# Requests for the later inputs moved: transposed x behind the first loads, x one tile a step

## The chip, the cores and the metric

The kernel runs on one core of a Trainium2 chip. The metric is the time of one execution on the device in microseconds (us). Names of engines: PE is TensorE (PEld its weight loads), DVE is VectorE, ACT is ScalarE, POOL is GpSimd, SP is SyncE. SPq stands for SP's instructions that issue DMAs.

## The reference

x is 64 sequences of 32 tokens with 512 features, in float32. For each token the reference computes a linear layer W (512 x 512), the logits of 8 experts (Wr), to which 5.0 is added for the expert that the sequence's id names, and a mixture of the two best experts, each a LoRA of rank 16:

```python
base = einsum('btd,od->bto', x, W)
logits = einsum('btd,ed->bte', x, Wr) + one_hot(ids) * 5.0
topw, topi = top_k(logits, 2)
gates = sum(one_hot(topi) * softmax(topw)[..., None], axis=-2)
h = einsum('btd,erd->bter', x, A)
out = x + base + 2.0 * einsum('bter,bte,eor->bto', h, gates, B)
```

## The kernel before, in words

**Tiles.** The 2048 tokens are 16 tiles of 128. The features stand on the partitions for the products, so x is read twice: as `xT_sb` (transposed, 256 KB a tile, the input of the matmuls) and as `x_sb` (256 KB a tile, for the residual x in the output). Both have room for all tiles, so a load never waits for a buffer. Every float32 product is made of three, with an upper and a lower part of each operand: ACT writes the upper part of a tile of xT (`x_hi`, L271), POOL the lower one (`x_lo`, L232). There are four slots for x_hi, x_lo and the PSUM tiles.

**A step of PE** (`step(t, j)`, L548 and L552 are the lines of `lora` in it): the heads of tile t (L516, 12 matmuls of 392 columns: half of W's outputs, h of all experts, and the logits), then the lora matmuls of tile t - 3 (6 of 256 columns), then the other half of W's outputs, the base (12 of 256). The heads wait for x_hi and x_lo of the tile and for the slot to be read (`heads_read`, which `out_rest(t - 4)` of DVE sets), the base for `out_made`, set by `out_base(t - 4)`. The first two tiles are computed chunk by chunk while weights and inputs land; the steps begin with tile 3.

**The gates.** When the heads of a tile are done, DVE finds the two best experts (`best_two`), forms the gates (`gates`; L375 to L380) and writes gh, the gated h (`gated`, L388). The lora matmuls need gh transposed. For tiles 1 to 13 (`MOVED`) this goes through DRAM: DVE transposes 32 x 32 blocks (`in_blocks`, L351), SP stores them (`blocks_out`, L178, 64 KB), waits for the store to land (L181), and reads them back in another order (`ghT_in`, L182, 64 KB). ACT copies what lands into ghT_hi (L277), and DVE makes ghT_lo from it (L337). For the others PE transposes.

**Orders.** Every engine has one order of instructions, written out by hand. What matters here:

- ACT, in the loop over t: ghT_upper(t - 3), x_upper(t + 1), exponential(t).
- DVE, around the first steps: ... best_two(3), out_base(0), ghT_lower(1), gates(3), out_rest(1), gated(3), in_blocks(3), best_two(4), out_base(1), ghT_lower(2), gates(4), gated(4), in_blocks(4), and then the loop that begins with out_rest(2).
- SP: the first loads (weights, xT of tiles 0 to 5, b, x of tiles 0 to 5, with nothing between them), then for t in 1 to 13: blocks_out(t), a load in some of the steps, ghT_in(t), and from t = 3 the store of the output of tile t - 3 (L171, 256 KB) as soon as that is made. All these transfers go out on SP; only the first two loads of ACT don't.

**The loads in the loop** (L199 to L206): in even steps t = 2 to 10 the xT of two tiles (512 KB) is requested, tiles 6 and 7 in step 2, tiles 14 and 15 in step 10; in steps 3, 5 and 7 x of three, three and four tiles (`X_LOADS`; 768, 768 and 1024 KB). Each waits for the load before it on the same semaphore. ACT's x_upper(t) waits for `xT_group`, DVE's out_rest(t) for `x_group`.

Of the kernel before, what the change touches and what calls it, by code (L numbers as in the profile page):

```python
# [17 lines left out]
TILES = TOKENS // P  # L18
# [6 lines left out]
SLOTS = 4  # L25
BATCH = 3
SQUARE = 32
PAIRS = 6
X_LOADS = {3: (6, 3), 5: (9, 3), 7: (12, 4)}
LANG_BIAS = 5.0  # L30
SCALING = 2.0
WARM_UP = 7
# [6 lines left out]
MOVED = range(1, 14)  # L39
LAG = 3  # L40


def cond_resid_program(nc: bass.Bass, first: bass.AP, xT: bass.AP, x: bass.AP,
# [11 lines left out]
    with ctx:  # L55
# [6 lines left out]
        def sem(name):  # L62
            return ctx.enter_context(nc.semaphore(name))
# [4 lines left out]
        x_sb = sb("x_sb", [P, TILES, D])  # L68
# [35 lines left out]
        x_landed = sem("x_landed")  # L104
        xT_third = sem("xT_third")
        xT_group = sem("xT_group")
        x_first = [sem(f"x_first{i}") for i in range(2)]
        x_group = sem("x_group")
        wh_landed = sem("wh_landed")
        wb_landed = sem("wb_landed")  # L110
        wb1_landed = sem("wb1_landed")
# [53 lines left out]
        @block.sync  # L165
        def _(sp):
            def load(dst, src, t, n, landed):
                sp.dma_start(dst[:, bass.ds(t, n), :], src[:, bass.ds(t, n), :]).then_inc(landed, 16)

            def store(t, n):  # L170
                sp.dma_start(out[:, bass.ds(t, n), :], out_sb[:, bass.ds(t, n), :]).then_inc(out_stored, 16)  # L171

            def load_xT(t, n, landed):
                load(xT_sb, xT, t - len(FIRST), n, landed)

            def blocks_out(t):
                sp.wait_ge(blocks_made, t - MOVED[0] + 1)
                sp.dma_start(gh_blocks[t], blocks[t % SLOTS][:, :]).then_inc(blocks_stored, 16)  # L178

            def ghT_in(t):  # L180
                sp.wait_ge(blocks_stored, 16 * (t - MOVED[0] + 1))  # L181
                sp.dma_start(ghT[t % SLOTS][:, :].rearrange("p (i c) -> p i c", c=SQUARE),  # L182
                              gh_blocks[t].rearrange("(i r) (j c) -> (r j) i c", r=SQUARE,
                                                     c=SQUARE)).then_inc(ghT_landed[t % 2], 16)

            sp.dma_start(first_sb[:, 0, 0:FIRST_X + IDS], first[:, 0, 0:FIRST_X + IDS]).then_inc(x_landed, 16)
            sp.dma_start(w_sb[:, 0, base_cols], w[:, 0, base_cols]).then_inc(wb_landed, 16)
            sp.dma_start(w_sb[:, 1, base_cols], w[:, 1, base_cols]).then_inc(wb1_landed, 16)
            for k in range(2, KC):
                sp.dma_start(first_sb[:, k, :], first[:, k, :]).then_inc(chunk_landed[k - 1], 16)  # L190
            load_xT(2, 1, xT_third)
            sp.dma_start(b_sb[:, :], b).then_inc(b_landed, 16)

            load_xT(3, BATCH, xT_group)
            load(x_sb, x, 0, BATCH, x_first[0])
            load(x_sb, x, BATCH, BATCH, x_first[1])
            for t in MOVED:
                blocks_out(t)
                if t % 2 == 0 and PAIRS + t - 2 < TILES:  # L199
                    sp.wait_ge(xT_group, 16 * (t // 2))  # L200
                    load_xT(PAIRS + t - 2, 2, xT_group)
                elif t in X_LOADS:
                    at, n = X_LOADS[t]
                    if at > X_LOADS[LAG][0]:
                        sp.wait_ge(x_group, 16 * ((t - LAG) // 2))
                    load(x_sb, x, at, n, x_group)  # L206
                ghT_in(t)
                if t >= LAG:
                    sp.wait_ge(out_made, t - LAG + 1)
                    store(t - LAG, 1)  # L210
            for t in range(MOVED[-1] - LAG + 1, TILES - 2):
                sp.wait_ge(out_made, t + 1)
                store(t, 1)

            for t in range(TILES - 2, TILES):
                sp.wait_ge(heads_read, t + 1)
                sp.dma_start(out[:, t, BASE:O], out_sb[:, t, BASE:O]).then_inc(out_stored, 16)
                sp.wait_ge(out_made, t + 1)
                sp.dma_start(out[:, t, 0:BASE], out_sb[:, t, 0:BASE]).then_inc(out_stored, 16)
            sp.wait_ge(out_stored, 16 * (TILES - 2 + 4))  # L220
# [32 lines left out]
        @block.scalar  # L253
        def _(act):
            def chunk_upper(k):
                nc.scalar.activation(x_hi[:, 0:2, chunks[k]], first_x[k], ACT.Copy).then_inc(chunk_hi_made, 1)

            def w_upper(k, cols):
                nc.scalar.activation(w_hi[:, k, cols], w_sb[:, k, cols], ACT.Copy).then_inc(w_hi_made, 1)  # L259

            def x_upper(t):
                s = t % SLOTS
                if t < 3:
                    act.wait_ge(xT_third, 16)
                elif t < PAIRS:
                    act.wait_ge(xT_group, 16)
                else:
                    act.wait_ge(xT_group, 16 * ((t - PAIRS) // 2 + 2))
                if t >= SLOTS:
                    act.wait_ge(base_done, t - SLOTS + 1)  # L270
                nc.scalar.activation(x_hi[:, s, :], xT_sb[:, t - len(FIRST), :], ACT.Copy).then_inc(x_hi_made, 1)  # L271

            def ghT_upper(t):
                s = t % SLOTS
                if t in MOVED:
                    act.wait_ge(ghT_landed[t % 2], 16 * ((t - MOVED[0]) // 2 + 1))
                    nc.scalar.activation(ghT_hi[s][:, :], ghT[s][:, :], ACT.Copy).then_inc(ghT_hi_made, 1)  # L277
                elif t < MOVED[0]:
                    act.wait_ge(transposed, t + 1)
                    nc.scalar.activation(ghT_hi[s][:, :], ghT_ps[t], ACT.Copy).then_inc(ghT_hi_made, 1)  # L280
                else:
                    act.wait_ge(transposed, t - len(MOVED) + 1)
                    nc.scalar.activation(ghT_hi[s][:, :], ghT_ps[t], ACT.Copy).then_inc(tail_hi_made, 1)

            def exponential(t):
                act.wait_ge(top_made, t + 1)
                nc.scalar.activation(e2[:, :], top[:, 0:1], ACT.Exp, scale=-1.0,  # L287
                                     bias=top[:, 1:2]).then_inc(e2_made, 1)

            act.dma_start(w_sb[:, 0, heads_cols], w[:, 0, heads_cols]).then_inc(wh_landed, 16)  # L290
            act.dma_start(first_sb[:, 1, 0:FIRST_X + IDS + HEADS],
                          first[:, 1, 0:FIRST_X + IDS + HEADS]).then_inc(chunk_landed[0], 16)
            act.wait_ge(x_landed, 16)
            chunk_upper(0)
            act.wait_ge(wb_landed, 16)
            w_upper(0, base_cols)
            for k in range(1, KC):
                act.wait_ge(chunk_landed[k - 1], 16)
                chunk_upper(k)
                if k == 1:  # L300
                    act.wait_ge(wb1_landed, 16)
                    w_upper(k, base_cols)
                else:
                    w_upper(k, all_cols)
            x_upper(2)
            act.wait_ge(b_landed, 16)
            nc.scalar.activation(b_hi[:, :], b_sb[:, :], ACT.Copy).then_inc(b_hi_made, 1)
            x_upper(3)
            exponential(0)
            exponential(1)  # L310
            ghT_upper(0)
            exponential(2)
            t0, t1, t2 = range(TILES - 3, TILES)
            for t in range(LAG, t0):
                if t > LAG:
                    ghT_upper(t - LAG)
                x_upper(t + 1)
                exponential(t)
            x_upper(t1)
            ghT_upper(t0 - 3)  # L320
            exponential(t0)
            ghT_upper(t0 - 2)
            x_upper(t2)
            ghT_upper(t0 - 1)
            exponential(t1)
            exponential(t2)
            ghT_upper(t0)
            ghT_upper(t1)
            ghT_upper(t2)

        @block.vector
        def _(dve):
# [61 lines left out]
            def out_rest(t):  # L394
                s = t % SLOTS
                dve.wait_ge(lora_heads_done, t + 1)
                if t < 2 * BATCH:
                    dve.wait_ge(x_first[t // BATCH], 16)
                else:
                    dve.wait_ge(x_group, 16 * min(t // BATCH - 1, len(X_LOADS)))  # L400
                nc.vector.tensor_tensor(out_sb[:, t, BASE:O], heads_ps[s][:, 0:REST], x_sb[:, t, BASE:O],  # L401
                                        ALU.add).then_inc(heads_read, 1)

# [308 lines left out]
```

## Time and profile before

| | |
|---|---|
| Time, median of 3 runs | 79.06 us (78.69 to 79.24) |
| The profiled execution, its time | 78.74 us |
| Its span in the trace | 76.9 us |
| PE busy | 73.1 us, 95% |
| DVE busy | 56.3 us, 73% |
| ACT busy, POOL busy | 21.7 us, 22.4 us |
| DMA | 15.96 MB, 207 GB/s over the span |

The span is what the trace of the core shows from the first to the last instruction; the time of the execution contains what lies around it, 1.8 us here. All times in the rows below count from the start of the span. An engine is busy while it computes; waiting and the issuing of DMAs don't count. Matmuls overlap, so the start of one to the start of the next is the better measure of PE's pace than the duration of one.

### The profile page before, as it was taken

The numbers are of one execution on the slowest core, as the hardware profiler recorded it, in microseconds if no ns is written. First come the engines' busy times: TensorE is split into PE (matmuls) and PEld (weight loads), VectorE is DVE, ScalarE is ACT, GpSimd is POOL, SyncE is SP. The second block draws the span as 40 slices with busy tenths as digits, with TensorE's granted clock in tenths as the row PEclk, the third lists the DMA queues.
The fourth block names the chain that finished last, engine by engine and source line by source line (L and its number), as shares of the span: only waits on it lengthen the run. The fifth ranks groups of instructions, "written<-read, shape, count | busy, mean of one in ns | idle before, by whom it ended". The sixth has DMA issues, their size and how long they took to land.

```text
span 76.9 us, 1531 instructions
## 1 busy us (share of the span) xinstructions
PE 73.1 (95%) x489; PEld 69.3 (90%) x489; DVE 56.3 (73%) x233; ACT 21.7 (28%) x56; POOL 22.4 (29%) x26
## 2 busy tenths in 40 slices
PE   5999999999999999999999999999999999999960
PEld 2268899999999999999979999999999999999950
DVE  0098487898698989694748654885899989888860
ACT  1671954114322214140143212340505051103100
POOL 4044729203360602415005600615244224000000
PEclk9999999999999999999999999999999999999999
DMA  1999999401383799789866999456861515176073
GB/s 13 310 355 357 409 425 425 173 9 34 68 234 77 162 364 241 267 203 325 209 243 186 234 335 366 151 171 196 241 211 38 170 34 170 34 223 222 7 273 136
DMA packets 14214, 15.96 MB, mean 207 GB/s; under 512 B 7680, under 2 KB 10368, under 8 KB 14080
## 3 DMA queue, kind: packets, MB, share of 16 engines
q1 hardware_dynamic: 13920, 15.35, 62.3%
q10 hardware_dynamic: 288, 0.53, 2.0%
q8 instruction: 3, 0.05, 0.3%
q14 instruction: 3, 0.02, 0.2%
HBM read 10.84 MB, written 5.05 MB: 206 GB/s over the span
## 4 chain that ended last, share of the span: by engine, by line
PE 74%; DMA 10%; DVE 9%; issue 2%; SPq 1%; ACT 0%; DVEq 0%
PE heads_ps L516 33%; PE base_ps L516 22%; DMA ghT<-gh_blocks 6%; PE heads_ps L548 4%; PE base_ps L586 4%; PE base_ps L548 4%; DMA gh_blocks<-blocks 4%; PE heads_ps L552 2%; PE base_ps L552 2%; DVE gate L380 2%; DVE out_sb L407 2%; DVE gh L388 1%; PE heads_ps L591 1%; SPq L171 1%; DVE top_at L366 1%
## 5 line engine op out<-in xcount | busy, mean ns | idle before, releaser
L232 POOL TENSOR_TENSOR x_lo<-xT_sb,x_hi 128x512 fp32r<-128x512 f32 x14 | 18.1, 1296 | 36.3 <-ACT x_hi L271 34.8
L516 PE MATMUL heads_ps<-w_hi,x_hi 128*128 128x392 f32 x63 | 21.6, 350 | 0.1
L516 PE MATMUL heads_ps<-w_lo,x_hi 128*128 128x392 f32 x63 | 20.9, 340 | 0.0
L516 PE MATMUL heads_ps<-w_hi,x_lo 128*128 128x392 f32 x63 | 20.5, 339 | 0.0
L516 PE MATMUL base_ps<-w_hi,x_lo 128*128 128x256 f32 x64 | 17.6, 281 | 0.0
L516 PE MATMUL base_ps<-w_hi,x_hi 128*128 128x256 f32 x64 | 17.6, 285 | 0.0
L516 PE MATMUL base_ps<-w_lo,x_hi 128*128 128x256 f32 x64 | 17.4, 280 | 0.0
L287 ACT ACTIVATE e<-top 128x1 f32<-128x1 f32 x16 | 4.7, 294 | 34.5 <-DVE top L363 34.5
L516 PEld LDWEIGHTS base_ps<-w_hi,x_hi 128*128 128x128 f32 x64 | 11.9, 188 | 0.5 <-ACT w_hi L259 0.5
L516 PEld LDWEIGHTS heads_ps<-w_hi,x_hi 128*128 128x128 f32 x63 | 11.6, 188 | 0.6 <-issue 0.5
L516 PEld LDWEIGHTS base_ps<-w_lo,x_hi 128*128 128x128 f32 x64 | 12.1, 189 | 0.0
L516 PEld LDWEIGHTS base_ps<-w_hi,x_lo 128*128 128x128 f32 x64 | 11.9, 188 | 0.0
L516 PEld LDWEIGHTS heads_ps<-w_lo,x_hi 128*128 128x128 f32 x63 | 11.7, 188 | 0.0
L516 PEld LDWEIGHTS heads_ps<-w_hi,x_lo 128*128 128x128 f32 x63 | 11.7, 188 | 0.0
L401 DVE TENSOR_TENSOR out_sb<-heads_ps,x_sb 128x256 f32<-128x256 f32 x16 | 6.7, 419 | 4.1 <-PE heads_ps L552 3.9
L271 ACT ACTIVATE x_hi<-xT_sb 128x512 fp32r<-128x512 f32 x14 | 8.6, 616 | 1.1 <-DMA xT_sb<-in_xT 1.1
L380 DVE SCALAR_TENSOR_TENSOR gate<-expert,top_atf,second 128x8 f32<-128x8 int32 x16 | 7.4, 460 | 0.0
L388 DVE SCALAR_TENSOR_TENSOR gh<-heads_ps,rden,gate 128x128 f32<-128x128 f32 x16 | 5.6, 350 | 1.6
L407 DVE TENSOR_TENSOR out_sb<-base_ps,x_sb 128x256 f32<-128x256 f32 x16 | 6.6, 412 | 0.0
L337 DVE TENSOR_TENSOR ghT_lo<-ghT,ghT_hi 128x128 fp32r<-128x128 f32 x13 | 4.6, 352 | 2.3 <-ACT ghT_hi L277 2.3
L277 ACT ACTIVATE ghT_hi<-ghT 128x128 fp32r<-128x128 f32 x13 | 4.0, 304 | 7.9 <-DMA ghT<-gh_blocks 7.9
L375 DVE TENSOR_SCALAR second<-expert,top_atf,e 128x8 f32<-128x8 int32 x16 | 5.5, 347 | 0.0
(46 smaller groups left out, 92.1 us busy)
## 6 DMA issues: line engine op xcount, KB each, us to landing
out<-out_sb SPq DMA_DIRECT2D x14, 256.0 KB, 2.4
x_sb<-in_x SPq DMA_DIRECT2D x4, 768.0 KB, 8.0
xT_sb<-in_xT SPq DMA_DIRECT2D x5, 512.0 KB, 4.4
x_sb<-in_x SPq DMA_DIRECT2D x1, 1024.0 KB, 5.8
first_sb<-in_first SPq DMA_DIRECT2D x2, 454.0 KB, 5.6
gh_blocks<-blocks SPq DMA_DIRECT2D x13, 64.0 KB, 1.9
ghT<-gh_blocks SPq DMA_DIRECT2D x13, 64.0 KB, 2.1
xT_sb<-in_xT SPq DMA_DIRECT2D x1, 768.0 KB, 7.7
```

What stands on the lines that cost most here:

```text
L232: nc.gpsimd.tensor_tensor(x_lo[:, s, :], xT_sb[:, t - len(FIRST), :], x_hi[:, s, :].bitcast(FP32), ALU.subtract).then_inc(x_lo_made, 1)
L271: nc.scalar.activation(x_hi[:, s, :], xT_sb[:, t - len(FIRST), :], ACT.Copy).then_inc(x_hi_made, 1)
L277: nc.scalar.activation(ghT_hi[s][:, :], ghT[s][:, :], ACT.Copy).then_inc(ghT_hi_made, 1)
L287: nc.scalar.activation(e2[:, :], top[:, 0:1], ACT.Exp, scale=-1.0, bias=top[:, 1:2]).then_inc(e2_made, 1)
L337: nc.vector.tensor_tensor(ghT_lo[s][:, :], ghT[s][:, :], ghT_hi[s][:, :].bitcast(FP32), ALU.subtract).then_inc(ghT_lo_made, 1)
L375: nc.vector.tensor_scalar(second[:, :], expert[:, :], top_atf[:, 1:2], e2[:, :], ALU.is_equal, ALU.mult).then_inc(second_made, 1)
L380: nc.vector.scalar_tensor_tensor(gate[:, :], expert[:, :], top_atf[:, 0:1], second[:, :], ALU.is_equal, ALU.add).then_inc(gate_made, 1)
L388: nc.vector.scalar_tensor_tensor(gh[s][:, :].rearrange("p (e r) -> p e r", r=R), heads_ps[s][:, REST:REST + ER].rearrange("p (e r) -> p e ...
L401: nc.vector.tensor_tensor(out_sb[:, t, BASE:O], heads_ps[s][:, 0:REST], x_sb[:, t, BASE:O], ALU.add).then_inc(heads_read, 1)
L407: nc.vector.tensor_tensor(out_sb[:, t, 0:BASE], base_ps[s][:, 0:BASE], x_sb[:, t, 0:BASE], ALU.add).then_inc(out_made, 1)
L516: return nc.tensor.matmul(dst, xs[:, s, chunks[k]], ws[:, k, cols], start=(k == 0 and n == 0), stop=(k == KC - 1 and n == last_n))
L548: nc.tensor.matmul(dst, ghT_hi[s][:, :], bs[:, cols], start=False, stop=False, skip_group_check=True)
```

## The change

The five loads of xT of tiles 6 to 15 are issued behind the first loads, before the first block store, each with a semaphore of its own. In the loop SP issues in each of the steps 1 to 10 the load of one tile of x (tiles 6 to 15, 256 KB), between the block store and the read back, again each with its own semaphore. SP's waits on earlier loads are gone. ACT and DVE wait for the new semaphores. Nothing else is changed.

```diff
-PAIRS = 6
-X_LOADS = {3: (6, 3), 5: (9, 3), 7: (12, 4)}
+SINGLES = 6
...
+        xT_pair = [sem(f"xT_pair{t}") for t in range(SINGLES, TILES, 2)]
         x_first = [sem(f"x_first{i}") for i in range(2)]
-        x_group = sem("x_group")
+        x_later = [sem(f"x_later{t}") for t in range(SINGLES, TILES)]
...
             load(x_sb, x, BATCH, BATCH, x_first[1])
+            for t in range(SINGLES, TILES, 2):
+                load_xT(t, 2, xT_pair[(t - SINGLES) // 2])
             for t in MOVED:
                 blocks_out(t)
-                if t % 2 == 0 and PAIRS + t - 2 < TILES:
-                    sp.wait_ge(xT_group, 16 * (t // 2))
-                    load_xT(PAIRS + t - 2, 2, xT_group)
-                elif t in X_LOADS:
-                    at, n = X_LOADS[t]
-                    if at > X_LOADS[LAG][0]:
-                        sp.wait_ge(x_group, 16 * ((t - LAG) // 2))
-                    load(x_sb, x, at, n, x_group)
+                if SINGLES + t - MOVED[0] < TILES:
+                    load(x_sb, x, SINGLES + t - MOVED[0], 1, x_later[t - MOVED[0]])
                 ghT_in(t)
...
-                    act.wait_ge(xT_group, 16 * ((t - PAIRS) // 2 + 2))
+                    act.wait_ge(xT_pair[(t - SINGLES) // 2], 16)
...
-                    dve.wait_ge(x_group, 16 * min(t // BATCH - 1, len(X_LOADS)))
+                    dve.wait_ge(x_later[t - SINGLES], 16)
```

## Rows read from the trace of the kernel before

**Rows 1.** The page of the kernel before: busy time of PE, its granted clock by slice

```profile
PE 73.1 (95%) x489; PEld 69.3 (90%) x489; DVE 56.3 (73%) x233; ACT 21.7 (28%) x56; POOL 22.4 (29%) x26
...
PEclk9999999999999999999999999999999999999999
```

**Rows 2.** Timeline of PE: start us, us, engine, line, operation, tiles, shape, count

```profile
22.27 0.28 PE L548 MATMUL heads_ps<-b_hi,ghT_hi 128*128 128x256 f32 x1
...
28.64 0.34 PE L516 MATMUL heads_ps<-w_hi,x_hi 128*128 128x392 f32 x1
...
35.01 0.28 PE L548 MATMUL heads_ps<-b_hi,ghT_hi 128*128 128x256 f32 x1
...
39.56 0.39 PE L548 MATMUL heads_ps<-b_hi,ghT_hi 128*128 128x256 f32 x1
...
43.98 0.28 PE L548 MATMUL heads_ps<-b_hi,ghT_hi 128*128 128x256 f32 x1
```

**Rows 3.** Timeline of ACT, the copies of ghT and xT of steps 4 and 8

```profile
20.76 0.31 ACT L277 ACTIVATE ghT_hi<-ghT 128x128 fp32r<-128x128 f32 x1 [0.29 <-DMA ghT<-gh_blocks]
20.98 0.61 ACT L271 ACTIVATE x_hi<-xT_sb 128x512 fp32r<-128x512 f32 x1
...
39.20 0.31 ACT L277 ACTIVATE ghT_hi<-ghT 128x128 fp32r<-128x128 f32 x1 [2.30 <-DMA ghT<-gh_blocks]
```

**Rows 4.** Timeline of SP: its DMA issues, start us and us of the issue

```profile
4.77 1.22 SPq L168 DMA_DIRECT2D x_sb<-in_x  x2
17.10 0.33 SPq L178 DMA_DIRECT2D gh_blocks<-blocks  x1
18.65 0.38 SPq L182 DMA_DIRECT2D ghT<-gh_blocks  x1
...
31.27 0.43 SPq L178 DMA_DIRECT2D gh_blocks<-blocks  x1
31.74 0.46 SPq L168 DMA_DIRECT2D x_sb<-in_x  x1
34.29 0.37 SPq L182 DMA_DIRECT2D ghT<-gh_blocks  x1
```

**Rows 5.** DMA issues of 30.7 to 34.6 us: count, KB each, us to landing

```profile
x_sb<-in_x SPq DMA_DIRECT2D x1, 768.0 KB, 7.3
...
gh_blocks<-blocks SPq DMA_DIRECT2D x1, 64.0 KB, 3.0
ghT<-gh_blocks SPq DMA_DIRECT2D x1, 64.0 KB, 4.9
```

**Rows 6.** DMA issues of 17 to 19 us: count, KB each, us to landing

```profile
gh_blocks<-blocks SPq DMA_DIRECT2D x1, 64.0 KB, 1.5
ghT<-gh_blocks SPq DMA_DIRECT2D x1, 64.0 KB, 2.1
```

**Rows 7.** Windows of 13 to 15 us: engines' busy time, PEclk, DMA share, GB/s

```profile
13.00:14.00 1.00, 1.00 (x8) 1.00 (x7) 1.00 (x2) 0.00 (x0) 0.94 (x1) 1.00 1.00 418
14.00:15.00 1.00, 1.00 (x9) 1.00 (x8) 0.79 (x5) 0.00 (x0) 0.00 (x0) 1.00 0.29 117
```

**Rows 8.** DMA issue of 5.42 to 6 us: count, KB, us to landing

```profile
x_sb<-in_x SPq DMA_DIRECT2D x1, 768.0 KB, 10.0
```

**Rows 9.** Timeline of DVE and POOL in steps 4, 5 and 8

```profile
21.40 0.28 DVE L337 TENSOR_TENSOR ghT_lo<-ghT,ghT_hi 128x128 fp32r<-128x128 f32 x1
...
21.77 1.29 POOL L232 TENSOR_TENSOR x_lo<-xT_sb,x_hi 128x512 fp32r<-128x512 f32 x1 [1.83 <-ACT x_hi L271]
21.92 1.16 DVE L380 SCALAR_TENSOR_TENSOR gate<-expert,top_atf,second 128x8 f32<-128x8 int32 x1
...
27.86 0.38 DVE L401 TENSOR_TENSOR out_sb<-heads_ps,x_sb 128x256 f32<-128x256 f32 x1
...
39.55 0.29 DVE L337 TENSOR_TENSOR ghT_lo<-ghT,ghT_hi 128x128 fp32r<-128x128 f32 x1 [1.38 <-ACT ghT_hi L277]
```

**Rows 10.** Timeline of PE at the start: the warm-up matmuls

```profile
0.77 3.15 PE L586 MATMUL base_ps<-const-bfloat16-1.0 128*128 128x512 bf16 x7 [0.77 <-PEq L704]
```

More of the change, by code:

```diff
@@ L264, in x_upper @@
                     act.wait_ge(xT_third, 16)
-                elif t < PAIRS:
+                elif t < SINGLES:
                     act.wait_ge(xT_group, 16)
                 else:
-                    act.wait_ge(xT_group, 16 * ((t - PAIRS) // 2 + 2))
+                    act.wait_ge(xT_pair[(t - SINGLES) // 2], 16)
                 if t >= SLOTS:
@@ L396, in out_rest @@
                 dve.wait_ge(lora_heads_done, t + 1)
-                if t < 2 * BATCH:
+                if t < SINGLES:
                     dve.wait_ge(x_first[t // BATCH], 16)
                 else:
-                    dve.wait_ge(x_group, 16 * min(t // BATCH - 1, len(X_LOADS)))
+                    dve.wait_ge(x_later[t - SINGLES], 16)
                 nc.vector.tensor_tensor(out_sb[:, t, BASE:O], heads_ps[s][:, 0:REST], x_sb[:, t, BASE:O],
```

## The prediction

> **What bounds the kernel now.** I read the page's busy line first, then the chain that ended last, then the waits of each engine, and last the timeline of the stages that the diff touches. The busy line gives PE 73.1 of 76.9 us at a granted clock that is full in every slice [rows 1]: the end is set by PE's instruction stream, and only what makes PE stand still, or lets it stand less, changes the time. The timeline of PE has a beat that shows where that happens: the first lora matmul of a step (L548) starts at 22.27 in step 4 and at 35.01 three steps later, so a step is (35.01 - 22.27) / 3 = 4.25 us; then come 39.56 and 43.98 [rows 2]. Two steps of 4.25 from 35.01 end at 43.51, so step 8 lost 43.98 - 43.51 = 0.47 us. That is the only stall of PE in the loop.
>
> Its cause is in the neighbouring rows. ghT of tile 5 was copied by ACT at 39.20, PE followed at 39.56 [rows 2, 3]. ACT had waited for the transfer of ghT: the block store of tile 5 was issued at 31.27 and took 3.0 us to land, the read back was issued at 34.29 and took 4.9 [rows 4, 5]. The same pair in tile 1, issued at 17.10 and 18.65 into empty queues, took 1.5 and 2.1 [rows 4, 6]. What stood ahead in tile 5 was the 768 KB load of x, issued at 31.74 with 7.3 us to landing: it landed at 39.04, and ghT, issued 2.5 us after it, at 34.29 + 4.9 = 39.18 [rows 4, 5]. I followed all issues of SP from 17 to 45 us in this way, and each lands after the one issued before it, small or large. So SP's transfers behave as one line, and a small one pays for all bytes ahead of it. The sum rests on this.
>
> **What the change removes.** The five requests of xT for tiles 6 to 15, 512 KB each, leave the loop, and x comes in ten pieces of 256 KB, not one of 768 to 1024 KB. A step then puts one 256 KB load, one 256 KB store and two small transfers in the line: about 0.66 MB, 1.6 us at 0.418 MB/us, in a step of 4.25. Ahead of a read back stand at most 256 KB of load (0.63 us) in place of 768. With that step 8's 0.47 us should go: -0.47. If some of it stays it is worth between 0 and 0.47.
>
> The waits of SP on earlier loads go too. They held nothing: they were satisfied when reached. The number of SP instructions hardly changes: five xT issues move to the start, where SP is otherwise idle from 6 us to the block store at 17.10 [rows 4]; five more x issues of some 0.45 us each stand between a block store and its read back, where SP waits for the store to land (1.2 us between the end of one issue and the start of the other [rows 4]). Cost nothing, as long as that cover is there; without it each read back is issued up to 0.45 us later, which PE sees only where ghT has less than that to spare. The new semaphores of ACT and DVE add waits only on data that is there: x of tile 6 is asked for in step 1, before its read back, and wanted eight steps later. Cost 0.
>
> **What the change adds.** The moved loads are 5 x 512 KB = 2.62 MB at the end of the first line. That line is full now: 418 GB/s at 13 to 14 us, and it runs out in the next microsecond (117 GB/s) [rows 7]. The last load of it, x of tiles 3 to 5, was issued at 5.43 (the second of the two issues at 4.77) and took 10.0 us to landing: 15.4 [rows 4, 8]. 2.62 MB / 0.418 = 6.3 us more, so the last moved load lands at 21.7. PE's own start isn't touched, since all it needs by 15 us is ahead of them.
>
> But the block store of tile 1 is issued at 17.10 [rows 4], now into the middle of that line. Before it landed at 18.6. Now it lands behind the loads, with the 0.15 us that ghT had behind x at 39 us: 21.85. SP stands in its wait (L181) and issues the read back then. x of tile 6 (256 KB) is ahead of that, but its bytes have gone by when the read back's begin, so I take the 2.1 us of tile 1 [rows 6]: ghT(1) lands at 23.97, and ACT copies it at 24.0 in place of 20.76 [rows 3]: 3.24 us late.
>
> How much PE had to spare: in step 8 the copy at 39.20 cost 0.47, so a copy at 38.73 would have cost nothing, 0.53 before the matmul's undelayed time of 39.26 (35.01 + 4.25). In step 4 that is 22.27 - 0.53 = 21.74; the copy at 20.76 had 0.98 to spare [rows 2, 3]. The stall is 3.24 - 0.98 = 2.26 us.
>
> Bounds. Below: if the loads drain faster or the skew between the DMA engines lets the store land 0.7 us earlier, the stall is 1.6. Above: if the read back takes 3 us among the others and the line drains 5% slower, it is 3.4. I take 2.26, since both durations are rows of the same transfers.
>
> Who waits with PE: behind ACT's copy stands x_hi of tile 5 (20.98, 0.22 after the copy [rows 3]), behind that x_lo on POOL (21.77 [rows 9]), and DVE stands at ghT_lo(1) with the gates of tile 3, the blocks of tile 3 and out_rest of tiles 1 and 2 behind it. All of these slip by 3.24 and PE only by 2.26, so they lose 0.98 against it. The tightest is out_rest(2), at 27.86 for 0.38 [rows 9], which the heads of step 6 wait for; these started at 28.64 [rows 2], 0.40 later. Shifted bluntly it would come 0.98 - 0.40 = 0.58 late. But DVE has slack of its own: ghT_lo could start 0.35 after the copy, as it did at 39.55, not 0.64 (21.40), and the gate that lasted 1.16 us because it began 0.15 after POOL's x_lo [rows 9] then begins 0.87 after the copy, 0.14 ahead of POOL's 1.01. That gives back 0.3 and 0.9 us. So I take 0, with 0.58 as upper bound. x_lo(5) ends at 24.0 + 1.01 + 1.3 = 26.3, and heads(5) wants it at 26.65 (28.64 - 4.25 + 2.26): no wait. ghT(2), stored 0.4 us after the read back of tile 1 is issued, lands near 26.5 and is wanted at 28.8 (22.27 + 4.25 + 2.26).
>
> **The sum.** +2.26 - 0.47 + 0 = +1.79 us. The profiled execution took 78.74 us with a span of 76.9, the runs have a median of 79.06; 78.74 becomes 80.53 and the median, 0.32 above it, 80.85. A measurement of this kernel tells about 1% (0.8 us) from no change, so this is slower.
>
> **Two rules weighed.** The line's rate is 418 GB/s in the rows [rows 7]. The Trainium skill (DMA: Bandwidth & Descriptors, Specifications) has an HBM limit of about 358 GB/s for a core; by that the moved loads would take 7.3 us, the stall would be 3.3 and the time 81.9. The trace is above that limit while loading, so the row decides.
>
> That small transfers land behind large ones is shown for all issues from 17 to 45 us, the pair at 31.74 and 34.29 among them [rows 4, 5]. The same page (Queues, rings and completion order) says that each DMA engine consumes the descriptors of a ring in order, which agrees, but also that "completion is **not FIFO per issuing engine**". If the second half ruled here, the block store would slip through, which is the first rival.
>
> **Rivals.** First, not slower: the block store of tile 1 isn't held by the loads, or by so little that the 0.98 us cover it. Then only step 8's stall changes, -0.47: 78.6. It decides from the point where ghT(1) lands before 21.7. For it: a store goes to HBM and the loads come from it, and the trace has no small store behind as much as 2 MB of loads. Against it: gh_blocks at 31.27 took 3.0 for 1.5 with loads and a store ahead. Second: the DVE slack isn't there (the gate does fall behind POOL), out_rest(2) comes 0.58 late, and the read back is slower by 0.3: 81.7. Third: during a pause of over 2 us PE's clock falls. At the start, after PE had been idle, seven warm-up matmuls of 512 columns took 3.15 us [rows 10], 0.45 each, the pace of 1.2 GHz; some 3.7 us at that pace cost 1.8 us: 82.7. Against it: the granted clock stays full in all slices [rows 1], but no pause as long as this is among them. The Trainium skill (TensorE: Matmul & The Clock Gate, The HAM clock gate) has the same two levels and the fall after idling.
>
> **How the numbers follow.** Forecast (stall of 1.6 to 3.4, nothing behind it) 0.65, first rival 0.15, second 0.13, third 0.05, something else 0.02. The likeliest gives 80.85. The range: from a stall of 1.6 with none of step 8's gain in doubt (80.2), lowered towards the first rival to 79.5, up to a stall of 3.4 or the second rival with a slow line, 82.1. Slower by over 1% (from 79.85) holds the forecast and rivals two and three, less a little for a mild stall: 0.80. Within 1%: most of the first rival, 0.15. Faster by over 1%: 0.05.
>
> **What would show it.** Right: gh_blocks(1) takes over 4 us to land; PE waits once for ACT's ghT_hi, about 2.2 us, at 22 to 24.5 us, and ACT and DVE with it; the DMA share is full to 20 us; L548 then keeps a beat of 4.25 with no stall in step 8. Wrong: gh_blocks(1) lands in under 2 us while xT loads are in flight, or PE waits again at 28 to 32 us for out_rest or x_lo, or matmuls behind the pause are spaced at twice 0.18 us.

## The result, and the profile after

The changed kernel takes 83.33 us in the median of 10 runs (82.01 to 84.88), the kernel before 79.31 us (78.69 to 80.67, 10 runs). Over the fast executions of both, which in the changed kernel are those with PE's clock at its full level, the ratio is 1.0417, with a 95% interval of 1.0356 to 1.0478. The forecast was 80.85 with a range of 79.5 to 82.1: the sign is right, the size less than half of what came, and the median is outside the range.

The profiled execution took 81.94 us with a span of 79.9: 3.2 us more time than the one of before, and 3.0 us more span. From the page, first the span, then busy times, clock and DMA share by slice:

```profile
span 79.9 us, 1538 instructions
...
PE 73.1 (91%) x489; PEld 69.4 (87%) x489; DVE 60.4 (76%) x233; ACT 21.0 (26%) x56; POOL 22.4 (28%) x26
...
PEclk9999999999999999999999999999999999999999
DMA  1999999999906355656555564637372425157073
```

PE works as long as before, 73.1 us [rows 1]; the 3.0 us of span are idle time of PE, nearly all in slices 12 and 13. The DMA share stays full to slice 11 (22 us). SP's timeline shows the store of tile 1 at 17.21 and the read back, which waits for it to land, at 23.05. Before they were at 17.10 and 18.65 [rows 4].

```profile
17.21 0.33 SPq L178 DMA_DIRECT2D gh_blocks<-blocks  x1
17.58 0.43 SPq L168 DMA_DIRECT2D x_sb<-in_x  x1
23.05 0.38 SPq L182 DMA_DIRECT2D ghT<-gh_blocks  x1
23.47 0.51 SPq L178 DMA_DIRECT2D gh_blocks<-blocks  x1
```

The two transfers that matter, with us to landing in the last column: the store of tile 1, and the last of the five moved loads (issued at 8.2, so it landed near 22.9).

```profile
gh_blocks<-blocks SPq DMA_DIRECT2D x1, 64.0 KB, 5.8
```

```profile
xT_sb<-in_xT SPq DMA_DIRECT2D x1, 512.0 KB, 14.6
```

ACT copies ghT(1) at 25.06, in place of 20.76 [rows 3], and PE stands until then (timeline of PE; L544 and L548 are L548 and L552 of before):

```profile
25.06 0.31 ACT L273 ACTIVATE ghT_hi<-ghT 128x128 fp32r<-128x128 f32 x1 [4.48 <-DMA ghT<-gh_blocks]
```

```profile
18.15 0.28 PE L544 MATMUL heads_ps<-b_hi,ghT_hi 128*128 128x256 f32 x1
...
25.42 0.38 PE L544 MATMUL heads_ps<-b_hi,ghT_hi 128*128 128x256 f32 x1 [2.85 <-ACT ghT_hi L273]
...
29.83 0.28 PE L544 MATMUL heads_ps<-b_hi,ghT_hi 128*128 128x256 f32 x1
...
34.08 0.28 PE L544 MATMUL heads_ps<-b_hi,ghT_hi 128*128 128x256 f32 x1
...
34.56 0.38 PE L548 MATMUL heads_ps<-b_hi,ghT_lo 128*128 128x256 f32 x1
...
38.55 0.28 PE L544 MATMUL heads_ps<-b_hi,ghT_hi 128*128 128x256 f32 x1
```

Without a stall L544 would come at 18.15 + 4.25 = 22.40, 4.25 us being a step's undisturbed time (the beat). It came at 25.42, and the next one, a full beat behind, at 29.83: the stall is 29.83 - 4.25 - 22.40 = 3.18 us. Then there is a second one that nobody forecast: from 34.08 to 38.55 it is 4.47 us, 0.22 over the beat, and in between the first matmul with ghT_lo (L548, 34.56) is stretched. The sum for the span: 3.18 + 0.22 + 0.14 (the first lora matmul, 18.15 in place of 18.01) - 0.47 = 3.07.

The median holds about 1 us more than the profiled execution's 81.94. In 12 executions of the changed kernel, five have a mean granted clock of 0.999 or more and take 81.9 to 82.5 us (mean 82.2); seven have 0.959 to 0.979 and take 83.2 to 84.9 (mean 83.8).

### The profile page after: what moved, and what is told of

Same layout as the page of the kernel before. It is cut to its first block, busy times and chain, and to the rows that moved or that the text cites. A ratio compares the mean times of both kernels' runs of the same rounds, so it can differ in the third digit from the quotient of the medians.

```text
span 79.9 us, 1538 instructions
## 1 busy us (share of the span) xinstructions
PE 73.1 (91%) x489; PEld 69.4 (87%) x489; DVE 60.4 (76%) x233; ACT 21.0 (26%) x56; POOL 22.4 (28%) x26
## 4 chain that ended last, share of the span: by engine, by line
PE 69%; DMA 16%; DVE 6%; ACT 2%; SPq 2%; issue 1%; DVEq 0%
PE heads_ps L512 32%; PE base_ps L512 23%; DMA gh_blocks<-blocks 7%; DMA first_sb<-in_first 7%; PE heads_ps L544 5%; PE base_ps L544 4%; PE heads_ps L548 3%; DMA ghT<-gh_blocks 2%; PE base_ps L548 2%; DVE second L371 2%; DVE gh L384 1%; ACT w_hi L255 1%; DVE top_at L362 1%; DVE out_sb L403 1%; SPq L188 1%
## 5 line engine op out<-in xcount | busy, mean ns | idle before, releaser
L512 PE MATMUL heads_ps<-w_hi,x_lo 128*128 128x392 f32 x63 | 20.5, 339 | 0.0
L333 DVE TENSOR_TENSOR ghT_lo<-ghT,ghT_hi 128x128 fp32r<-128x128 f32 x13 | 9.7, 749 | 3.8 <-ACT ghT_hi L273 3.8
L544 PE MATMUL heads_ps<-b_hi,ghT_hi 128*128 128x256 f32 x16 | 4.6, 288 | 2.9 <-ACT ghT_hi L273 2.9
L376 DVE SCALAR_TENSOR_TENSOR gate<-expert,top_atf,second 128x8 f32<-128x8 int32 x16 | 6.4, 402 | 0.0
L544 PEld LDWEIGHTS heads_ps<-b_hi,ghT_hi 128*128 128x128 f32 x16 | 3.0, 188 | 3.2 <-ACT ghT_hi L273 3.2
```

The costliest lines, as they stand in the source:

```text
L333: nc.vector.tensor_tensor(ghT_lo[s][:, :], ghT[s][:, :], ghT_hi[s][:, :].bitcast(FP32), ALU.subtract).then_inc(ghT_lo_made, 1)
L376: nc.vector.scalar_tensor_tensor(gate[:, :], expert[:, :], top_atf[:, 0:1], second[:, :], ALU.is_equal, ALU.add).then_inc(gate_made, 1)
L512: return nc.tensor.matmul(dst, xs[:, s, chunks[k]], ws[:, k, cols], start=(k == 0 and n == 0), stop=(k == KC - 1 and n == last_n))
L544: nc.tensor.matmul(dst, ghT_hi[s][:, :], bs[:, cols], start=False, stop=False, skip_group_check=True)
```

## The experiments

Medians. The fifth column counts the executions whose mean granted clock was under 0.99; outside is the mean of time less span. A dash stands where there is no ratio. The ratios of e1, e3 and f3 contain executions with a lowered clock, and a run of four executions gives its median only roughly.

| run | what | median, us | ratio to before (95%) | clocks under 0.99 | outside, us |
|---|---|---|---|---|---|
| e1_again | the changed kernel | 83.22 | 1.0495 (1.0426 to 1.0564) | 5 of 6 | 2.06 |
| e2_fill | PE busy in the pause | 82.24 | 1.0431 (1.0371 to 1.0491) | 0 of 6 | 1.98 |
| e3_act_queue | moved loads issued by ACT | 83.82 | 1.0673 (1.0601 to 1.0745) | 3 of 4 | 1.81 |
| e4_ahead2 | two loads ahead | 79.08 | 1.0036 (1.0003 to 1.0068) | 0 of 10 | 2.09 |
| f1_spare | before, 14 unused semaphores | 78.98 | 1.0024 (0.9980 to 1.0069) | 0 of 12 | 1.81 |
| f2_lean2 | two ahead, four semaphores | 78.97 | 1.0031 (0.9993 to 1.0069) | 0 of 12 | 2.08 |
| f3_pool_queue | moved loads issued by GpSimd | 83.35 | 1.0518 (1.0418 to 1.0618) | 3 of 4 | 1.84 |
| f4_ahead3 | three loads ahead | 80.01 | 1.0169 (1.0100 to 1.0238) | 0 of 4 | 1.91 |
| g1_singles | only x one tile a step | 78.62 | 1.0006 (0.9944 to 1.0069) | 0 of 4 | 1.89 |
| g2_xt_only | only xT ahead | 83.17 | - | 3 of 4 | 1.83 |
| g3_pairs | two ahead, x in pairs | 78.70 | 1.0025 (0.9963 to 1.0086) | 0 of 6 | 1.79 |
| g4_pairs_lo | the same, ghT_lo earlier | 78.54 | 0.9980 (0.9918 to 1.0042) | 0 of 6 | 1.80 |

The kernel before, run beside them, had medians of 78.77 (e), 79.09 (f) and 78.90 us (g), no clock under 0.995, and 1.82 us outside the span.

### The clock: the changed kernel again, and with PE kept busy

> The changed kernel once more, for the clock. Theory A (the 3.2 us pause of PE lowers its clock in some executions, and that is what the median holds above the profiled execution): of the executions about half have a mean granted clock under 0.985 and take 1 to 2.5 us more; those at 1.00 lie at 82.0 to 82.5 us. Rival B (the clock falls for reasons outside the kernel): the kernel before, run beside it, shows lowered clocks as often.

Five of the six executions had a lowered clock, where about half had been expected, and none of the 17 of the kernel before beside them: theory A holds. The timeline of e1_again and its windows (columns: window, length, busy times of PE, PEld, DVE, ACT, POOL, then PEclk, DMA share, GB/s):

```profile
24.00:25.00 1.00, 0.00 (x0) 0.00 (x0) 0.00 (x0) 0.00 (x0) 0.00 (x0) 1.00 0.34 54
25.00:26.00 1.00, 0.00 (x0) 0.00 (x0) 0.01 (x1) 0.36 (x2) 0.00 (x0) 0.76 0.67 124
26.00:27.00 1.00, 0.99 (x4) 1.00 (x5) 0.74 (x4) 0.47 (x1) 0.35 (x1) 0.50 0.61 221
...
28.00:29.00 1.00, 1.00 (x7) 1.00 (x6) 0.79 (x4) 0.04 (x1) 0.00 (x0) 0.54 0.00 0
29.00:30.00 1.00, 1.00 (x9) 1.00 (x9) 0.94 (x7) 0.97 (x3) 0.00 (x0) 1.00 0.22 66
```

```profile
26.00 0.58 PE L544 MATMUL heads_ps<-b_hi,ghT_hi 128*128 128x256 f32 x1 [2.94 <-ACT ghT_hi L273]
...
31.67 0.28 PE L544 MATMUL heads_ps<-b_hi,ghT_hi 128*128 128x256 f32 x1
```

PE had stopped at 23.07. The granted clock fell at about 25.5 (a mean of 0.76 over that microsecond), stayed at 0.5, the 1.2 GHz level, and was back to 1.0, 2.4 GHz, just before 29. The step took 31.67 - 26.00 = 5.67 us in place of the 4.41 of the profiled execution, where PE stood just as long: 1.26 us lost. The Trainium skill (TensorE: Matmul & The Clock Gate, The HAM clock gate) describes these two levels and the fall after idling; the trace agrees.

```diff
-            step(4, 4)
+            heads_ready(4)
+            heads(0, range(KC)).then_inc(heads_done, 1)
+            for _ in range(26):
+                nc.tensor.matmul(base_ps[SLOTS - 1][:, BASE:O], ones, ones_moving[:, 0:BASE],
+                                 start=True, stop=True)
+            lora_of(4 - LAG, 4 - LAG)
...
```

> In step 4 PE has 26 matmuls of 256 columns on constants (2.8 us, into an unused part of a PSUM bank) ahead of the lora matmuls that wait for ghT of tile 1. The wait itself is not touched. Theory A: PE ends at the same time as in the changed kernel at full clock (82.0 to 82.5 us), the executions with a lowered clock are gone, and the median falls by about 1 us to 82.3. Rival B: the clock is lowered as often as without the filling, median 83.3. Whoever holds that the stall isn't PE's wait for ghT: the filling adds its 2.8 us, 85 or more.

The filling writes beside sums of tile 3 in the same bank and changes part of the output. PE's timeline has it ahead of the lora matmul, which still waits 0.52 us for ACT:

```profile
22.26 3.09 PE L656 MATMUL base_ps<-const-bfloat16-1.0 128*128 128x256 bf16 x26
25.87 0.38 PE L544 MATMUL heads_ps<-b_hi,ghT_hi 128*128 128x256 f32 x1 [0.52 <-ACT ghT_hi L273]
```

The lora matmul starts 0.36 us after ACT's copy (at 25.51), as in the changed kernel (25.06 and 25.42), so the filling delayed nothing; the store itself landed 0.4 us later in this execution. All six executions have a clock of 0.999 or more, in place of one of six in e1_again on the same chip. The median falls from 83.22 to 82.24, the 1 us that was expected. So the pause lowers the clock, in most executions but not in all, and with it comes a loss that the profiled execution of the changed kernel doesn't show.

### Where the line stands: other issuers

```diff
             exponential(0)
+            for t in range(SINGLES, TILES, 2):
+                at = bass.ds(t - len(FIRST), 2)
+                act.dma_start(xT_sb[:, at, :], xT[:, at, :]).then_inc(xT_pair[(t - SINGLES) // 2], 16)
```

> The five moved loads are issued by ACT behind its first exponential (about 12.5 us), the rest is the changed kernel. Theory L (small transfers wait because they stand behind the loads in SP's own line): the DMA engines are as full until 21 us, but the block store of tile 1 lands in 2 to 3 us, ghT before 22.5, PE's stall in step 4 is under 0.8 us, and the time is 78.5 to 79.5. Rival M (any small transfer suffers while the DMA engines are full, whoever issues the loads): store and read back take 5 us and 3 us, the stall stays near 3 us and the time at 82 or more.

SP's own loop over these loads is gone. Theory L fell. SP's timeline, then the DMA queues at 18 to 20 us and at 21 to 22 us (q10 is ACT's, q1 SP's; packets, MB, share of 16 engines):

```profile
17.86 0.33 SPq L178 DMA_DIRECT2D gh_blocks<-blocks  x1
...
23.98 0.38 SPq L182 DMA_DIRECT2D ghT<-gh_blocks  x1
```

```profile
q10 hardware_dynamic: 226, 0.82, 100.7%
```

```profile
q10 hardware_dynamic: 76, 0.26, 63.5%
q1 hardware_dynamic: 155, 0.14, 40.7%
```

The store, alone in SP's queue with x of tile 6, still took 6.1 us to land, and no packet of q1 moved at 18 to 20 us while ACT's ran at a full share. Its packets are there at 21 to 22, as ACT's run out.

> The five moved loads are issued by GpSimd behind its second x_lo (about 14 us). With ACT as issuer the store of tile 1 had no packet moving until the loads of ACT were done, so the line is common to SP and ACT. Theory G (the line is in what SP and ACT share ahead of the DMA engines, the making of the descriptors): loads of GpSimd don't stand in it, and the store of tile 1, issued at 17.2, lands in 2 to 3 us although the DMA engines are busy; PE's stall in step 4 under 1 us. Theory E (the line is in the DMA engines themselves): the store again lands at the loads' end, 22 us or later, stall 3 us or more.

The edit is the same with pool.dma_start behind x_lower(3). SP's timeline, and the queues at 19 to 20 us and at 21 to 22 us (q0 is GpSimd's):

```profile
17.19 0.33 SPq L178 DMA_DIRECT2D gh_blocks<-blocks  x1
...
23.52 0.38 SPq L182 DMA_DIRECT2D ghT<-gh_blocks  x1
```

```profile
q0 software_dynamic: 110, 0.40, 101.7%
```

```profile
q0 software_dynamic: 103, 0.36, 89.3%
q1 hardware_dynamic: 84, 0.04, 14.2%
```

Here too the store landed at 23.5, 6.3 us after its issue, and q1 moved nothing at 19 to 20 us. So the line isn't SP's queue, nor what SP and ACT share alone: loads that any issuer has asked for hold the store. But it is no strict line. The first packet of q1 moved between 20.5 and 20.75 in f3 and between 21.0 and 21.25 in e3, over 3 us after the store's issue; from then on the packets of both queues moved side by side. In f3 the last of GpSimd's loads, issued near 16.2 with 9.1 us to landing, came in after the store. Whether what held q1 for those 3 us was the bytes ahead of it or a time, these runs don't separate. The Trainium skill (DMA: Bandwidth & Descriptors, Issuing engines are not separate DMA queues) says that all issuers use the same 16 engines, and the trace agrees. The same page (Queues, rings and completion order) says that an engine goes round the queues packet by packet; by that the store's packets would have gone in turn with the loads' from about 18 us on. The trace agrees only from 20.5 us (f3) and 21 us (e3) on; for the 3 us before that these two runs show otherwise, and they decide.

### How much may go ahead

AHEAD is the number of xT loads behind the first ones: 2 in e4, 3 in f4.

```diff
-            for t in range(SINGLES, TILES, 2):
+            for t in range(SINGLES, SINGLES + 2 * AHEAD, 2):
                 load_xT(t, 2, xT_pair[(t - SINGLES) // 2])
             for t in MOVED:
                 blocks_out(t)
+                if t % 2 == 0 and SINGLES + 2 * AHEAD <= SINGLES + t - 2 < TILES:
+                    load_xT(SINGLES + t - 2, 2, xT_pair[(t - 2) // 2])
```

> Only the first two xT loads (tiles 6 to 9, 1.05 MB) are issued behind the first loads, the other three stay in steps 6, 8 and 10; x one tile a step as in the change. Theory L: the line lasts to 17.9 us, the block store of tile 1 lands by 19.2, ghT by 21.3, which the 0.98 us of slack cover: no stall in step 4, none in step 8, 78.74 - 0.47 = 78.3 for the profiled execution. If a moved load costs by its mere presence ahead of the store, not by its bytes, there is a stall of 1 us or more, 80 and above.

> Three xT loads ahead (1.57 MB), two in the loop. By bytes the line lasts 15.4 + 3.75 = 19.2 us for the last moved load. If the 16 KB packet of instructions that held one DMA engine for 1.1 us in the changed kernel comes again in that line, the store of tile 1 lands at 20.3, ghT at 22.4 and the stall in step 4 is 22.4 - 21.74 = 0.7 us (0.1 of it made good by the smaller loads later); without it 19.35, 21.4, and no stall. Either way no lowered clock.

Store and read back of tile 1 on SP's timeline, with two loads ahead and then with three:

```profile
16.80 0.33 SPq L179 DMA_DIRECT2D gh_blocks<-blocks  x1
...
18.83 0.38 SPq L183 DMA_DIRECT2D ghT<-gh_blocks  x1
```

```profile
17.24 0.33 SPq L179 DMA_DIRECT2D gh_blocks<-blocks  x1
...
20.99 0.38 SPq L183 DMA_DIRECT2D ghT<-gh_blocks  x1
```

With two, the store landed in 2.0 us and PE had no stall in step 4, as worked out; with three it landed at 20.99, and the stall was 1.08 us, over the 0.7 that was forecast. With five it is 23.05 and 3.18. None of the 14 executions with two or three ahead had a lowered clock. The profiled execution with two ahead took 78.36 us, as worked out, but the median is 0.3 us over the kernel before: the gain of 0.47 didn't come.

By bytes alone the line ends at 19.2 with three loads and at 21.7 with five. What comes on top is visible in the changed kernel's windows, and in the instruction queue at 18 to 19 us:

```profile
19.00:20.00 1.00, 1.00 (x11) 1.00 (x10) 0.98 (x4) 0.00 (x0) 1.00 (x1) 1.00 0.95 377
...
21.50:22.00 0.50, 0.50 (x5) 0.50 (x4) 0.10 (x1) 0.00 (x0) 0.00 (x0) 1.00 0.80 301
22.00:22.50 0.50, 0.50 (x4) 0.24 (x2) 0.00 (x0) 0.00 (x0) 0.00 (x0) 1.00 0.19 72
22.50:23.00 0.50, 0.07 (x1) 0.00 (x0) 0.00 (x0) 0.00 (x0) 0.00 (x0) 1.00 0.07 27
```

```profile
q8 instruction: 1, 0.02, 6.9%
```

The bulk is over at 22.0, about as the bytes say (21.5 to 22.0 still at 301 GB/s). What moves from 22.5 to 23 is a share of 0.07, one engine of 16. At 18 to 19 us one packet of instructions, 16 KB, took 6.9% of 16 engine-microseconds, 1.1 us on one engine. Before, it came at 16 to 17 us, when nothing else was moving. It has about the size of the delay (1.2 us), and it lies in the line in the runs with five and three loads, while with two it came at 16 to 17 us, as the line ran out. That fits; it was not isolated, since nothing in a run took the packet out of the line. With three loads the bulk was over at 20.0 and one engine's share went on to 21.0; the store landed 1.8 us behind the 19.2 of the bytes, more than the packet alone would give. What the rest is stays open; x of tile 6 and the store itself, 0.33 MB or 0.8 us at that rate, move at that time too.

### The rest of the change, and two small terms

> Only the first half of the change: five xT loads ahead, x in the three large loads of before. Step 4 stalls by 3.0 to 3.3 us as in the changed kernel (store of tile 1 lands near 23), a lowered clock in half of the executions or more, median 82.5 to 83.5; time less span 1.82 by theory S, since SP has 46 transfers as before.

> Only the second half of the change: x one tile a step, all xT loads where they were in the kernel before. Nothing stands ahead of the store of tile 1, so no stall in step 4: step 4's lora at the normal beat. Theory S (the time outside the span grows with the number of SP's transfers, 53 here for 46 before): time less span 2.05. Theory P (once ghT lands early, ACT hands x_hi to POOL just before DVE reaches ghT_lo, and DVE's two-input copy is held until POOL is done): ghT_lo 0.75 us in the mean and one stall of PE of 0.2 to 0.3 in a step between 30 and 36 us. Median 78.9 to 79.2.

The first half of the change has the whole loss (83.17 us, store landed at 23.07), the second half none (ratio 1.0006). In g2 the first lora matmul was 0.9 us later (19.05), for a reason that no run here shows, and the stall in the profile was 2.21, not the 3.0 to 3.3 expected: the store's landing is fixed by the line, not by PE's pace. The stall of 0.2 us that theory P wanted in g1 was not there, and ghT_lo took 0.55 us in the mean, not 0.75.

> The kernel before with 14 more semaphores that nothing uses. Time less span was 1.82 us in the executions of the kernel before and 2.03 to 2.09 in those of the changed kernel and of the one with two loads ahead, but 1.81 with the loads on ACT's queue. If allocated semaphores cost: time less span rises to 2.05 and the median by 0.25 us. If they don't: unchanged at 1.82.

Unused semaphores cost nothing. This run also answers a question that wasn't asked. It is the kernel before in all but name, and step 8 has no stall in it:

```profile
35.24 0.28 PE L549 MATMUL heads_ps<-b_hi,ghT_hi 128*128 128x256 f32 x1
...
39.49 0.28 PE L549 MATMUL heads_ps<-b_hi,ghT_hi 128*128 128x256 f32 x1
```

Here ACT copied ghT(5) at 38.49, in the kernel before at 39.20 [rows 3]. So the 0.47 us of [rows 2] are in one of two profiled executions of the same work, where ghT(5) landed later, and not in each.

> Two xT loads ahead, three in the loop, x one tile a step, as in the earlier run with two loads ahead, but with two semaphores in turn for xT and two for x in place of 5 and 10, and SP waiting for the load two before. If semaphores cost: time less span 1.85, median 0.2 us under the run with 15 semaphores, 78.6 or less, and under the kernel before. If it is the number or order of SP's transfers: time less span stays 2.05, median as the kernel before.

> Two xT loads ahead, three in steps 6, 8 and 10, x in five loads of two tiles in steps 3 to 11, four semaphores in turn: 48 transfers of SP. Theory S: time less span 1.85, so 0.2 under the runs with x one tile a step: median 78.75. If time less span is 2.05 here too, the number of transfers isn't its cause.

Time less span is 2.08 with four semaphores and 53 transfers of SP and 1.79 with 48, so it goes with the transfers rather than with the semaphores. In e1, e2, g1 and f4, with 53 transfers too, single executions have 1.8 and others 2.0 to 2.2, so it is a cost that comes in some executions only. What lies behind it stays open.

```diff
                 best_two(t)
+                ghT_lower(t - LAG + 1)
                 gates(t)
                 gated(t)
-                ghT_lower(t - LAG + 1)
```

> The same, with ghT_lo ahead of the gates in DVE's loop. Theory P: ghT_lo then runs before POOL's x_lo begins, its mean falls to 0.3 to 0.4 us, the gate may be held in its place (0.4 to 1.2 us, which PE doesn't wait for), and the stall of 0.2 to 0.3 us of PE between 30 and 36 us goes: median 78.5, faster than both kernels. If PE's stall stays, ghT_lo isn't what it waits for.

The second stall. In the changed kernel POOL's x_lo starts just ahead of DVE's ghT_lo, and that lasts 1.17 us and not 0.28:

```profile
33.06 1.30 POOL L228 TENSOR_TENSOR x_lo<-xT_sb,x_hi 128x512 fp32r<-128x512 f32 x1 [2.79 <-ACT x_hi L267]
...
33.34 1.17 DVE L333 TENSOR_TENSOR ghT_lo<-ghT,ghT_hi 128x128 fp32r<-128x128 f32 x1
```

It ends when POOL's does, and 0.05 us later PE has what L548 at 34.56 waited for. In the kernel before, ACT waited for ghT in 8 of 13 tiles, in the changed one in 2; I read this as what kept POOL's start behind ghT_lo there. In g3, from one lora matmul to the next (timeline of PE, DVE and POOL), and then in g4:

```profile
29.89 1.29 POOL L236 TENSOR_TENSOR x_lo<-xT_sb,x_hi 128x512 fp32r<-128x512 f32 x1 [2.80 <-ACT x_hi L275]
...
30.17 1.16 DVE L341 TENSOR_TENSOR ghT_lo<-ghT,ghT_hi 128x128 fp32r<-128x128 f32 x1
...
30.84 0.28 PE L552 MATMUL heads_ps<-b_hi,ghT_hi 128*128 128x256 f32 x1
...
35.35 0.28 PE L552 MATMUL heads_ps<-b_hi,ghT_hi 128*128 128x256 f32 x1
```

```profile
31.15 0.28 PE L552 MATMUL heads_ps<-b_hi,ghT_hi 128*128 128x256 f32 x1
...
33.28 0.29 DVE L341 TENSOR_TENSOR ghT_lo<-ghT,ghT_hi 128x128 fp32r<-128x128 f32 x1
...
33.97 1.30 POOL L236 TENSOR_TENSOR x_lo<-xT_sb,x_hi 128x512 fp32r<-128x512 f32 x1 [2.46 <-ACT x_hi L275]
...
35.40 0.28 PE L552 MATMUL heads_ps<-b_hi,ghT_hi 128*128 128x256 f32 x1
```

In g3 the step has 4.51 us, in g4 4.25, with ghT_lo done before POOL starts; its mean goes from 682 to 287 ns. The collision is what held PE there. e4 and f2 show a step of this kind too (4.54 and 4.53 us, from 30.45 and 31.10). The version g4 was expected to be faster than both kernels; it is level with the kernel before (0.998, 0.992 to 1.004), and 0.16 us under g3 is less than these runs can tell. In the beat that f1 and g4 show there is no stall of PE left that moving loads could take away.

## Why the prediction was wrong

Two terms failed. The stall was mis-sized, 2.26 us for 3.18, because the landing of the store was put at 21.85 and came at 23.05. And the lowered clock was set at nothing in the sum, as a rival with 0.05, where it follows from the stall itself in most executions. From the forecast of 80.85, the stall adds 0.92, the second stall and the later first lora matmul 0.36, and the time outside the span 0.2: 82.3, which is where the executions with a full clock lie (mean 82.2). The clock adds some 1.1 us to the median, 83.33. The way the change went, and the wait that it adds, were forecast from the right rows.

- **That the store of tile 1 waits behind the moved loads, and PE for ghT(1): right.** It is the whole of the effect (g2, e4).
- **The line's end, mis-sized.** 21.85 for the store's landing was worked out from bytes, and 23.05 came. The bulk ended by 22.0, and one DMA engine went on for another 1 us; why it did is only argued (the instruction packet). This made ACT's copy 1.06 us later than forecast (25.06 for 24.0); PE itself was 0.14 later, so the stall came out 0.92 larger.
- **The read back's 2.1 us and the slack of 0.98 us: right.** It took 2.0, and a copy at 25.06 gives, by the prediction's own rule, 25.06 + 0.53 - 22.40 = 3.19 us; 3.18 were measured. The stall of 2.26 was wrong by its input alone.
- **-0.47 for step 8: wrong.** A stall seen in one profile was booked as a gain of every run, and the ratios of e4, f2 and g1 (1.0036, 1.0031 and 1.0006) show no gain. In the profiled pair it came true by luck, since the execution of before that was profiled had it.
- **DVE's slack: right for its place.** The gate began 0.14 us ahead of POOL, as worked out (next fence), and out_rest(2) wasn't late. But a collision of the same kind came two steps later with ghT_lo, 0.22 us.

```profile
25.93 0.23 DVE L376 SCALAR_TENSOR_TENSOR gate<-expert,top_atf,second 128x8 f32<-128x8 int32 x1
...
26.07 1.29 POOL L228 TENSOR_TENSOR x_lo<-xT_sb,x_hi 128x512 fp32r<-128x512 f32 x1 [6.03 <-ACT x_hi L267]
```

- **That SP's queue is the line: too narrow.** Loads of ACT or GpSimd hold the store as long (e3, f3). It made no difference to the number, but it would have misled whoever had moved the loads to another engine as a remedy.
- **SP's issues, miscounted.** x comes in ten loads in place of three, so there are seven more issues (53 transfers of SP for 46) and not five. Between store and read back they cost PE nothing: g1 has them all, and its ratio is 1.0006.
- **The third rival, given 0.05, came true beside the forecast.** It was set against it, as if the clock fell or the pause stayed. With a pause of 3 us it fell in 7 of 12 executions and cost 1.6 us there; it was priced at 1.8. The argument against it, that the clock is full in all slices, was empty: there was no pause in that trace to fall in. That row is also full over the warm-up matmuls at the start [rows 10], which took 0.45 us for 512 columns where the filling of e2, at full clock, took 3.09 / 26 = 0.12 for 256; so it doesn't show the slow pace there.
- **Outside the span** 0.2 us came that the sum held at nothing.

In full: 3.18 + 0.22 + 0.14 - 0.47 + 0.2 = 3.3 us for the profiled pair (measured 3.2), and about 1 us more in the median for the clock.

## What to carry to other kernels

A request put earlier is free only if nothing small and urgent is issued while it drains: work out when the line ends, and compare with the issue time and the slack of what comes next; here 1.05 MB fitted, and 1.57 and 2.62 MB didn't. Giving the loads to another issuer was no way out. Add to the bytes what one DMA engine may be late by, here 1.0 to 1.2 us. When a sum has PE standing for as long as it did here (2.2 to 3.5 us), book the lowered clock on top, and book as a gain no stall that is in one profile only.

## What the runs showed of the hardware

- A 64 KB store that took 1.5 us into empty queues [rows 6] took 5.8 to 6.3 us behind loads, whether these came from its own issuer, from ACT or from GpSimd. Behind another issuer's loads it moved no packet for over 3 us, and then went beside them.
- PE had stood since 23.07 when its clock went to 1.2 GHz at about 25.5; it was back just before 29, with PE at work again from 26.00 (e1_again). With the pause in the kernel (the changed kernel, e1, e3, f3, g2) it fell in 21 of 30 executions, without one, or with one of 1 us, in none.
- DVE's ghT_lo, which reads two inputs from SBUF, takes 0.28 us alone and 1.17 us when it starts behind a POOL subtraction of 1.3 us (x_lo). The gate does the same (1.16 us, [rows 9]).
